# A masked attention pass whose output projection is done in high and low parts

### What does this kernel compute?

```python
qkv = (x @ W_qkv).reshape(Bx, Nx, 3, H, D)          # 16 heads of 16
...
logits = jnp.einsum('bqhd,bkhd->bhqk', q * scale, k)
def masked_attn(tok_mask):
    key_mask = jnp.concatenate([jnp.ones((Bx, REG), bool), tok_mask], axis=1)
    l = jnp.where(key_mask[:, None, None, :], logits, -jnp.inf)
    a = jax.nn.softmax(l, axis=-1)
    return jnp.einsum('bhqk,bkhd->bqhd', a, v)
...
out = jnp.concatenate([reg_out, tok_out], axis=1).reshape(Bx, Nx, Cx)
return out @ W_proj + b_proj
```

### Which lines change?

The projection `oT @ wp` becomes three passes per k-tile over tiles of type F32R: high by low, low by high and high by high. ScalarE's copy of the transposed outputs writes the high part, and a new subtraction on VectorE, behind the softmax of the next pair, writes the low part. The weights are split once, ahead of the loop. Elsewhere several semaphores that counted up one after the other are merged into one; no wait changes its meaning by that.

```diff
-    oT = sbuf(c, "oT", [P, KT, P])
+    oT_hi, oT_lo = (sbuf(c, n, [P, KT, P], F32R) for n in ("oT_hi", "oT_lo"))
+    wp_hi, wp_lo = (sbuf(c, n, [P, KT, D], F32R) for n in ("wp_hi", "wp_lo"))
...
         def projected(i):
-            pe.wait_ge(S["oT_done"], i + 1)
+            pe.wait_ge(S["oT_lo"], i + 1)
             at_least(pe, S["x1_done"], i)
             for kk in range(KT):
-                m = pe.matmul(px, oT[:, kk], wp[:, kk], start=(kk == 0), stop=(kk == KT - 1))
+                pe.matmul(px, oT_hi[:, kk], wp_lo[:, kk], start=(kk == 0), stop=False)
+                pe.matmul(px, oT_lo[:, kk], wp_hi[:, kk], start=False, stop=False)
+                m = pe.matmul(px, oT_hi[:, kk], wp_hi[:, kk], start=False, stop=(kk == KT - 1))
             m.then_inc(S["x_ps"], 1)
 
         scores(0, 0)
-        pe.wait_ge(S["w_loaded"], 32)
+        pe.wait_ge(S["wp_lo"], 1)
...
+        def out_low(i):
+            dve.wait_ge(S["oT_hi"], i + 1)
+            at_least(dve, S["x_ps"], i)
+            dve.tensor_tensor(oT_lo[:], poT, oT_hi[:].bitcast(F32), ALU.subtract).then_inc(S["oT_lo"], 1)
+
+        dve.wait_ge(S["wp_hi"], 1)
+        dve.tensor_tensor(wp_lo[:], wp[:], wp_hi[:].bitcast(F32), ALU.subtract).then_inc(S["wp_lo"], 1)
         softmax_top(0, 0)
...
             if more(i):
                 softmax_top(i + 1, (j + 1) % BODY)
+            if not isinstance(i, int) or i >= 1:
+                out_low(i - 1)
...
         registers(PAIRS - 1)
+        out_low(PAIRS - 1)
         residual(PAIRS - 1, (PAIRS - 1) % BODY)
...
         def out(i):
             act.wait_ge(S["oT_ps"], i * 2 + 2)
             at_least(act, S["x_ps"], i)
-            act.copy(oT[:], poT).then_inc(S["oT_done"], 1)
+            act.copy(oT_hi[:], poT).then_inc(S["oT_hi"], 1)
...
+        act.wait_ge(S["w_loaded"], 32)
+        act.copy(wp_hi[:], wp[:]).then_inc(S["wp_hi"], 1)
         exps(0, 0)
```

More of the change, by code:

```diff
@@ L225, in star_pass @@
             "p_key_loaded", "p_wv_loaded", "p_wo_loaded", "p_rest_loaded"))
-        condT_ps, condT_done, ak_ps, av_ps, av_done, avw_ps, avw_done = (sem(s, n) for n in (
-            "p_condT_ps", "p_condT_done", "p_ak_ps", "p_av_ps", "p_av_done", "p_avw_ps", "p_avw_done"))
+        cond_ps, condT_done, av_done, avw_done = (sem(s, n) for n in ("p_cond_ps", "p_condT_done", "p_av_done", "p_avw_done"))
         hi_done, g_step, g_root = (sem(s, n) for n in ("p_hi_done", "p_g_step", "p_g_root"))
@@ L261, in _ @@
                 m = pe.transpose(pst[:, 0, k * B:(k + 1) * B], cond[:, k * P:(k + 1) * P], ident[0:B, 0:B])
-            m.then_inc(condT_ps, 1)
+            m.then_inc(cond_ps, 1)
             pe.wait_ge(condT_done, 1)
-            for w, out, ready in ((wk, psa[:, 0], ak_ps), (wv, psa[:, 1], av_ps)):
+            for w, out in ((wk, psa[:, 0]), (wv, psa[:, 1])):
                 if w is wv:
@@ L270, in _ @@
                                       start=(k == 0), stop=(k == KT - 1))
-                m.then_inc(ready, 1)
+                m.then_inc(cond_ps, 1)
             pe.wait_ge(av_done, 1)
@@ L280, in _ @@
                                   wo[64 * a:64 * a + 64, n], start=True, stop=True)
-                m.then_inc(avw_ps, 1)
+                m.then_inc(cond_ps, 1)
         @block.vector
@@ L289, in _ @@
             dve.wait_ge(key_loaded, 64)
-            dve.wait_ge(condT_ps, 1)
+            dve.wait_ge(cond_ps, 1)
             dve.tensor_copy(condT[:].rearrange("p k b -> p (k b)"), pst[:, 0, 0:KT * B]).then_inc(condT_done, 1)
-            dve.wait_ge(ak_ps, 1)
+            dve.wait_ge(cond_ps, 2)
             dve.tensor_tensor(akT[:], psa[:, 0].rearrange("p (m b) -> p m b", b=B), bc(bk[:], [P, HT, B]), ALU.add)
-            dve.wait_ge(av_ps, 1)
+            dve.wait_ge(cond_ps, 3)
             dve.tensor_tensor(avT[:], psa[:, 1].rearrange("p (m b) -> p m b", b=B), bc(bv[:], [P, HT, B]),
@@ L299, in _ @@
             for n in range(H0 // 2):
-                dve.wait_ge(avw_ps, n + 1)
+                dve.wait_ge(cond_ps, n + 4)
                 dve.tensor_copy(avw_rows[:, 2 * n:2 * n + 2], psv[:, 2 * (n % 2):2 * (n % 2) + 2, 0:D]).then_inc(avw_done, 1)
@@ L900, in classes @@
     ps_f = c.enter_context(nc.psum_tensor("cls_f", [P, 512], F32))
-    rooted, ext_done, extT_ps, end_set, end_ps, rows_done, rows_ps, rows_out, pad_zero = (sem(c, "c_" + n) for n in (
-        "rooted", "ext_done", "extT_ps", "end_set", "end_ps", "rows_done", "rows_ps", "rows_out", "pad_zero"))
+    rooted, ends_done, turned, rows_out, pad_zero = (sem(c, "c_" + n) for n in (
+        "rooted", "ends_done", "turned", "rows_out", "pad_zero"))
     step = sem(c, "c_step")
@@ L965, in _ @@
     def _(pe):
[L966 to L972, removed]
+        pe.wait_ge(ends_done, 1)
+        pe.transpose(ps_s[0:2, 0:P], ext[:], ident).then_inc(turned, 1)
+        pe.wait_ge(ends_done, 2)
+        pe.matmul(ps_s[:, P:P + 2], ones2[:], endrow[:], start=True, stop=True).then_inc(turned, 1)
+        pe.wait_ge(ends_done, 3)
         for u in range(2):
@@ L976, in _ @@
                 m = pe.transpose(bank[0:4, j * P:(j + 1) * P], rows[:, :, 2 * u + j], ident)
-            m.then_inc(rows_ps, 1)
-        pe.transpose(ps_t[:, 0:P], rows[:].rearrange("p r j -> p (r j)"), ident).then_inc(rows_ps, 1)
+            m.then_inc(turned, 1)
+        pe.transpose(ps_t[:, 0:P], rows[:].rearrange("p r j -> p (r j)"), ident).then_inc(turned, 1)
     @block.vector
@@ L1001, in _ @@
         dve.tensor_reduce(ext[:, 0:1], low[:], X, ALU.max)
-        dve.tensor_reduce(ext[:, 1:2], high[:], X, ALU.max).then_inc(ext_done, 1)
+        dve.tensor_reduce(ext[:, 1:2], high[:], X, ALU.max).then_inc(ends_done, 1)
         then(dve.tensor_scalar(far[:], const("is_tok"), -1.0, 1.0, ALU.mult, ALU.add))
-        dve.wait_ge(extT_ps, 1)
+        dve.wait_ge(turned, 1)
         then(dve.tensor_reduce(ends[:], ps_s[0:2, 0:P], X, ALU.max))
-        dve.tensor_tensor(endrow[:], ident[0:2, 0:2], ends[:].broadcast_to([2, 2]), ALU.mult).then_inc(end_set, 1)
-        dve.wait_ge(end_ps, 1)
+        dve.tensor_tensor(endrow[:], ident[0:2, 0:2], ends[:].broadcast_to([2, 2]), ALU.mult).then_inc(ends_done, 1)
+        dve.wait_ge(turned, 2)
         then(dve.tensor_copy(both[:], ps_s[:, P:P + 2]))
@@ L1016, in _ @@
         dve.tensor_scalar(rows[:, 2], rows[:, 1], NEG, None, ALU.mult)
-        dve.tensor_scalar(rows[:, 3], low[:], NEG, None, ALU.mult).then_inc(rows_done, 1)
+        dve.tensor_scalar(rows[:, 3], low[:], NEG, None, ALU.mult).then_inc(ends_done, 1)
         for u in range(2):
-            dve.wait_ge(rows_ps, u + 1)
+            dve.wait_ge(turned, u + 3)
             dve.tensor_copy(rows4[:, u * GT:(u + 1) * GT], (ps_f, ps_s)[u][0:4, 0:GT]).then_inc(rows_out, 1)
-        dve.wait_ge(rows_ps, 3)
+        dve.wait_ge(turned, 5)
         dve.tensor_copy(rowsT[:], ps_t[:, 0:P]).then_inc(rows_out, 1)
@@ L1053, in masked_pass @@
     names = ("rq_set s_ps max_done sub_done exp_done pT_ps pT_done r_ps norm_step o_done "
-             "reg_step reg_done oT_ps oT_done x_ps xb_done x1_done x1T_ps x1T_done")
+             "reg_step reg_done oT_ps oT_hi oT_lo wp_hi wp_lo x_ps xb_done x1_done x1T_ps x1T_done")
     S = {n: sem(c, "m_" + n) for n in names.split()}
@@ L1208, in turned_out @@
                 pe.wait_ge(S["reg_done"], i + 1)
-                at_least(pe, S["oT_done"], i)
+                at_least(pe, S["oT_lo"], i)
             else:
```

### What does the profiler show before the change?

One profiled execution on the slowest core, in us unless ns is written; L12 is line 12 of the kernel. 1 busy time (PEld: TensorE's weight loads), 2 busy tenths in 40 slices (PEclk: granted clock), 3 DMA queues, 4 the chain that ended last, 5 costly groups with the idle time before them and its releaser, 6 DMA issues. The chain is left out here.

```text
span 1362.3 us, 42799 instructions
## 1 busy us (share of the span) xinstructions
PE 1240.4 (91%) x17154; PEld 1148.9 (84%) x17154; DVE 784.0 (58%) x1513; ACT 482.5 (35%) x1012; POOL 253.4 (19%) x513
## 2 busy tenths in 40 slices
PE   6599999999999999835899999869999999799997
PEld 4599999999999999734677777669999999798997
DVE  3666666666666666443466666454444443457775
ACT  2133333333333333412344444322222222254553
POOL 0021121221111111112122222160000000024442
PEclk9799999999999999877799999879999999898999
DMA  5201111111111110043555454191111111325550
GB/s 177 49 16 39 42 39 34 33 33 33 33 33 33 33 33 26 28 92 93 132 123 120 102 118 108 41 208 24 27 28 31 31 31 32 117 77 157 170 175 20
DMA packets 96081, 94.50 MB, mean 69 GB/s; under 512 B 21746, under 2 KB 90611, under 8 KB 95824
## 3 DMA queue, kind: packets, MB, share of 16 engines
q1 hardware_dynamic: 92208, 85.81, 24.6%
q0 software_dynamic: 2688, 7.17, 1.8%
q10 hardware_dynamic: 1120, 0.59, 0.2%
HBM read 63.96 MB, written 30.15 MB: 69 GB/s over the span
## 5 line engine op out<-in xcount | busy, mean ns | idle before, releaser
L840 POOL TENSOR_TENSOR pkey<-prob,sm 128x256 f32<-128x256 f32 x128 | 75.2, 614 | 424.0 <-DVE sm L658 424.0
L1592 ACT ACTIVATE fk<-ph,rb 128x64 f32<-128x64 f32 x128 | 34.5, 314 | 173.6 <-PE ph L1499 173.3
L1357 ACT COPY mprobT<-mps 128x512 f32<-128x512 f32 x64 | 37.4, 585 | 125.4 <-PE mps L1200 125.4
L1633 DVE TENSOR_SCALAR fk<-pm,ob 128x256 f32<-128x256 f32 x112 | 49.1, 479 | 47.4 <-PE pm L1516 47.4
L1514 PE MATMUL pm<-h_hi,ew_lo 128*128 128x256 f32 x224 | 66.1, 295 | 8.5 <-DVE h_lo L1638 8.5
L760 ACT ACTIVATE prob<-prob 128x528 f32<-128x528 f32 x64 | 42.6, 665 | 82.0 <-DVE prob L651 82.0
L1499 PEld LDWEIGHTS ph<-fk,wh 128*128 128x128 f32 x512 | 65.7, 197 | 6.0 <-ACT fk L1592 5.1
L1499 PE MATMUL ph<-fk,wh 128*128 128x64 f32 x512 | 66.7, 275 | 4.4 <-ACT fk L1592 4.4
L1142 POOL TENSOR_TENSOR rq<-q_pad,rq_one 16x40 f32<-16x40 f32 x128 | 32.1, 250 | 194.7 <-PE mps L1183 159.5
L1540 PE MATMUL py<-w_hi,hid_lo 128*128 128x256 f32 x224 | 66.6, 298 | 0.0
L1325 DVE TENSOR_TENSOR x<-mps,xb 128x256 f32<-128x256 f32 x32 | 13.6, 425 | 88.7 <-PE mps L1257 81.4
(11 more groups left out here) (340 smaller groups left out, 4306.8 us busy)
## 6 DMA issues: line engine op xcount, KB each, us to landing
fk<-in_L_ffn_w SPq DMA_DIRECT2D x16, 1024.0 KB, 7.6
v_half<-fv_d SPq DMA_DIRECT2D x32, 272.0 KB, 4.3
fv_d<-x1T SPq DMA_DIRECT2D x16, 272.0 KB
xrow<-in_x SPq DMA_DIRECT2D x16, 256.0 KB, 2.6
fq_d<-x1T SPq DMA_DIRECT2D x32, 128.0 KB
fk_d<-x1T SPq DMA_DIRECT2D x32, 128.0 KB
mxrow<-in_x SPq DMA_DIRECT2D x16, 256.0 KB, 4.6
hx_d<-x SPq DMA_DIRECT2D x32, 128.0 KB, 2.9
```

The source lines that it names most:

```text
L840: m = pool.tensor_tensor(pkey[:, SPB * half:SPB * half + SPB, q], prob[u][:, half, q, :, 1 - q:1 - q + L], bc(sm[u][:, half, q], [P, SPB, ...
L1633: dve.tensor_scalar(hid[:, f], pm[i % 2][:, m * 2 * P:(m + 1) * 2 * P], ob1[:, f:f + 1], 0.0, ALU.add, ALU.max).then_inc(mlp["hid_done"], 2)
```

### What were the times without the change?

| | |
|---|---|
| time, median of 3 runs | 1355.9 us (1355.58 to 1360.06) |
| the profiled execution: its time, its span | 1364.28 us, 1362.3 us |
| its mean granted TensorE clock | 0.949 |
| busy: TensorE matmul, VectorE, ScalarE, GpSimd | 1240.4, 784.0, 482.5, 253.4 us |
| 740 to 780 us, busy: TensorE matmul, VectorE, ScalarE, GpSimd | 38.69, 26.72, 17.14, 9.95 us |
| granted clock 660 to 700 us, 700 to 740 us | 0.79, 1.00 |
| longest idle of VectorE in the masked pass | 81.4 us in 31 waits for the projection (L1257) |

### What was predicted before the run?

TensorE was taken to bound the masked pass of 32 pairs. A gain of 5.4 us less 0.6 us gave 4.8 us, hence 1351.1 us; predicted was 1351.0 us, range 1345.5 to 1357.5.

### What happened to the run time?

Run time stayed within half a per cent, down by 0.4%.

The kernel took 1352.0 us (median of 17 runs) against 1355.9 us before (17 runs). The ratio is 0.996, with a 95% interval of 0.9942 to 0.9978: between 3.0 and 7.9 us faster. Two of the 17 runs were slow ones, over 1.5% above the fastest, and the ratios in this text leave such runs out, so they are not the quotient of the medians, which differ by 3.9 us. The profiled execution took 1356.62 us, its span is 1354.8 us, its mean granted clock 0.945. Over the 17 timed executions the mean granted clock has a median of 0.952; the kernel of before had 0.953 in 35 executions on the chip of the experiments.

A forecast was written before the change was run, and what follows sets the result against it.

The forecast's parts named there:

- The gain per pair: Projection on TensorE in the masked pass: 0.96 us in place of 1.13, 0.17 us less per pair, 5.4 us over 32.
- The pair: Masked pass, paced by TensorE: one pair of streams takes 7.61 us before the change.
- The subtraction is hidden: VectorE behind each pair's softmax: the added 0.42 us subtraction ends some 0.7 us before TensorE needs the low part.
- The price at the two ends: Weight split at the start, mostly inside the wait for first keys, plus the last pair's unhidden subtraction: 0.6 us lost.
- The way to the other side: Masked pass: low part 0.4 us late per pair loses 12.8 us, about 1364 us; slower by over 0.5%: 0.11.

### Why was the prediction right, and where its terms were off?

The main cause of the outcome is the one forecast: TensorE bounds the masked pass, and the projection as six F32R matmuls keeps it for a shorter time than two full-precision matmuls did. A pair of streams takes 7.12 us in place of 7.27 us, 0.155 us less; 32 such pairs would give 5.0 us. With the projection alone put back to full precision, and all the added work kept, a pair took 7.28 us and the ratio to before was 0.9997 (0.9964 to 1.0030). With the merged semaphores alone a pair took 7.27 us and the ratio was 0.9996 (0.9968 to 1.0025). The gain of the pair vanishes with that one edit of the projection, and the gain of the whole, 1352.0 us against 1355.9 us, is of the size that it gives.

- **The gain per pair.** Forecast were 0.17 us, by the time from the first start to the last end, 1.13 us against 0.96 us. The trace has 0.97 us. Start to start of what follows is the better measure, as the last matmul's end overlaps with the next: 1.06 us before and 0.89 to 0.91 us after, and the pairs became 0.155 us shorter. Close, and by the right mechanism. The Trainium skill says in "FP8 and Floating Point Precision" (TensorE Precision Notes) that true FP32 takes four passes through the array. With one pass for each F32R matmul, which is an assumption, eight passes become six, a quarter less: an estimate from that page of 0.27 us of 1.06. The trace agrees in the direction and shows less, 0.15 to 0.17 us, and the measurement decides.
- **The pair.** The prediction read 7.61 us from one pair. That was the longest of a group of four; they take 7.04 to 7.61 us and 7.27 on average. The sum didn't hang on it, but a rule is to read the period over the loop body, here four pairs.
- **The subtraction is hidden.** Forecast were 0.42 us on VectorE with 0.7 us to spare. Measured are 0.41 us and 0.67 us in the three shorter pairs of a loop body. In the longest, which is the kind that the prediction read, it was 0.92 us, as the subtraction starts before the record of the softmax ends and its own time was counted with some slack. That 0.7 us meets the 0.67 us of the other pairs is luck. A second subtraction of the same size left a pair at 7.11 us; three more made TensorE wait 0.3 us. So the spare time lies between 0.33 and 1.0 us beyond the subtraction.
- **The price at the two ends.** Taken back were 0.6 us, on the ground that the split of the weights falls into the wait for the first keys. That step was mis-sized, and its reason was incomplete: the split waits in a place where VectorE is idle, but it slows GpSimd, which is on the path. Rows of after:

```profile
621.51 0.62 ACT L1386 CAST wp_hi<-wp 128x512 fp32r<-128x512 f32 x1 [27.60 <-PEq L161]
621.59 1.68 POOL L1142 TENSOR_TENSOR rq<-q_pad,rq_one 16x40 f32<-16x40 f32 x4 [21.74 <-POOLq L161]
...
622.16 0.69 DVE L1335 TENSOR_TENSOR wp_lo<-wp,wp_hi 128x512 fp32r<-128x512 f32 x1 [17.42 <-ACT wp_hi L1386]
```

  And of before:

```profile
621.74 1.17 POOL L1142 TENSOR_TENSOR rq<-q_pad,rq_one 16x40 f32<-16x40 f32 x4 [21.45 <-POOLq L161]
```

  The first scores wait for these four scalings, which take 1.68 us in place of 1.17 us while the weights are subtracted, both operands in SBUF. It was 1.68 us in each of the five kernels that split the weights and 1.17 us in the two that don't. One of the four is stretched: the first two and the last take 0.25 us each, and the third, from 622.20 to 622.96, takes 0.76 us, while the subtraction runs from 622.16 to 622.85. ScalarE's split ran beside the first two, which were not stretched. The Trainium skill, "VectorE: DVE Perf Modes" (Two Vector instructions with no wait between them), says that VectorE reads the second of two SBUF inputs through an interface that it shares with GpSimd. The trace agrees, by the 0.76 us in place of 0.25 us. At the end of the pass TensorE waits openly for the last low part:

```profile
873.68 0.42 DVE L1332 TENSOR_TENSOR oT_lo<-mps,oT_hi 128x256 fp32r<-128x256 f32 x1 [3.26 <-ACT oT_hi L1376]
...
874.16 0.58 PE L1257 MATMUL mps<-wp_lo,oT_hi 128*128 128x256 f32 x1 [0.32 <-DVE oT_lo L1332]
```

  Together 0.5 + 0.3 = 0.8 us against the 0.6 us taken back. With the projection put back to full precision, and the clock higher there, the wait for the last low part was 0.47 us, so 0.3 is a lower figure. The sum with measured terms is 5.0 - 0.8 = 4.2 us; the medians differ by 3.9 us, and a ratio of 0.996 is 5.4 us. The interval, 3.0 to 7.9 us, can't tell these sums apart.
- **The way to the other side.** Named was a low part that comes too late. It is real, and was 0.67 us of VectorE work away: with three more subtractions a pair took 7.75 us, 0.63 us more than after the change. It costs more than its wait, for the clock fell as well, which the prediction didn't count.

What stays open is whether the first pairs give their share. The times from start to start of the register scores, in the one profiled execution of each kernel:

| kernel | first 8 pairs | next 23 pairs | longest wait for a store |
|---|---|---|---|
| before | 66.1 us | 167.9 us | 7.3 us |
| merged semaphores alone | 61.7 us | 166.9 us | 5.7 us |
| the change, projection in full precision | 63.2 us | 167.1 us | 5.1 us |
| the change | 66.4 us | 163.1 us | 5.9 us |
| the change, one more subtraction | 65.4 us | 162.9 us | 7.7 us |
| the change, one pass in place of three | 68.6 us | 154.3 us | 7.8 us |

From the ninth pair on the two kernels with six F32R matmuls are 3.8 to 5.0 us faster than the three in full precision. In the first eight pairs no gain is seen: they spread by 7 us. There a residual waits for the DMA that stores an earlier one, and the clock was at its lower level for different times (granted 0.94 before and 0.75 after between 625 and 660 us). What is gained or lost ahead of that wait, the 0.5 us of the slower GpSimd with it, may disappear in it. On the other side a projection at the lower clock gains more: the last of the pass took 2.07 us before and 1.64 us after. So 32 x 0.155 us is an extrapolation. The two profiled executions don't give the total either: their spans differ by 7.5 us, and only 1.6 us of that lies ahead of the recurrence.

### What carries over to other kernels?

Where TensorE bounds a loop, a full-precision matmul of 128x128 by 128x256 costs more than three F32R passes, but only by 0.08 us here: it pays if the splits are hidden, and the place of the subtraction decides that, so read how early the low part is in the shortest pass of the loop body, not in one that was picked. A constant operand is split once, outside the loop, yet look what that split shares with the engine that the first matmuls wait for. Time such a small gain from the period of the loop in the trace, where it repeats to 0.02 us; the totals of single executions spread by 10 us and more. Before multiplying it by the number of passes, look for stretches of the loop that wait for something else, as the first eight pairs do here for a store.

### What did the runs show of the hardware?

- TensorE's clock fell more often where TensorE had more small gaps. With three spare subtractions TensorE waited 0.2 to 0.3 us for the low part in three pairs of four, its busy time between 740 and 780 us fell from 38.48 to 37.62 us, and the clock was at 1.2 GHz for a short stretch every few pairs: granted 0.93 to 0.96 in all three 40 us stretches from 700 to 820 us. The change itself had 1.00 in all three, and the kernel of before 1.00, 1.00 and 0.96, so a fall can come without the added waits too.
- A kernel with less work for TensorE can be granted less clock. With one pass in place of three the median of the mean granted clock fell from 0.953 to 0.944 over the timed executions, and of about 19 us that the pairs' length promised against before, 32 x (7.27 - 6.68) us, the total showed 4.9 to 13.9. What lowered the clock wasn't tried.
- Four small GpSimd operations of together 1.17 us took 1.68 us while VectorE did one subtraction of 128x512 with both operands in SBUF: the one that fell together with it took 0.76 us in place of 0.25 us. In the steady stretch the four take 1.17 to 1.21 us before and after, but there VectorE's subtraction of each pair, which has one operand in PSUM, never runs at the same time, so these runs don't show whether it would slow them.
